# Loading and masking the mixing weights chunk by chunk in a two-layer transformer kernel

**Profiler page.** One profiled execution on the slowest core, in us unless ns is written; L12 is line 12 of the kernel. 1 busy time (PEld: TensorE's weight loads), 2 busy tenths in 40 slices (PEclk: granted clock), 3 DMA queues, 4 the chain that ended last, 5 costly groups with the idle time before them and its releaser, 6 DMA issues. The chain is left out here.

```text
span 175.8 us, 2902 instructions; the slowest of 8 cores (171.9 to 175.8 us)
## 1 busy us (share of the span) xinstructions
PE 158.9 (90%) x1029; PEld 139.4 (79%) x1029; DVE 124.9 (71%) x238; ACT 88.5 (50%) x157; POOL 63.4 (36%) x67
## 2 busy tenths in 40 slices
PE   7643999999999999999999999999999999999920
PEld 7542777799999888888888999999799888898820
DVE  0663957785877566358978765577698888999782
ACT  3602536555955735155663455422478875652511
POOL 2007329872334468144734443541230641000001
PEclk9996699999999999999999999999999999999995
DMA  4985898443065600899997545460000000100001
GB/s 144 198 179 213 213 263 242 123 180 111 9 214 178 210 0 0 185 272 234 365 347 223 178 173 179 121 183 0 0 0 2 6 0 5 59 0 0 0 0 60
DMA packets 9518, 22.28 MB, mean 127 GB/s; under 512 B 1568, under 2 KB 1952, under 8 KB 9504
## 3 DMA queue, kind: packets, MB, share of 16 engines
q1 hardware_dynamic: 9360, 22.04, 42.8%
q10 hardware_dynamic: 144, 0.07, 0.1%
HBM read 21.84 MB, written 0.26 MB: 126 GB/s over the span
## 5 line engine op out<-in xcount | busy, mean ns | idle before, releaser
L444 POOL TENSOR_TENSOR wgu_lo<-raw_gu,wgu_hi 128x512 fp32r<-128x512 f32 x18 | 29.4, 1633 | 37.3 <-ACT wgu_hi L550 37.3
L1191 PE MATMUL ring<-xT_hi,wgu_hi 128*128 128x256 f32 (+1 forms) x120 | 35.6, 318 | 0.0
L1192 PE MATMUL ring<-xT_hi,wgu_lo 128*128 128x256 f32 (+1 forms) x120 | 35.6, 318 | 0.0
L438 POOL TENSOR_TENSOR rstd<-mv,minus_half 128x1 f32<-128x1 f32 x19 | 10.8, 569 | 49.0 <-DVE mv L780 49.0
L1191 PEld LDWEIGHTS ring<-xT_hi,wgu_hi 128*128 128x128 f32 x120 | 22.8, 190 | 2.3 <-ACT xT_hi L544 0.4
L1192 PEld LDWEIGHTS ring<-xT_hi,wgu_lo 128*128 128x128 f32 x120 | 22.8, 190 | 1.8
L1195 PE MATMUL ring<-xT_lo,wgu_hi 128*128 128x256 f32 (+1 forms) x120 | 23.6, 318 | 0.0
L579 ACT CAST g_hi<-y 128x256 fp32r<-128x256 f32 (+2 forms) x17 | 8.0, 470 | 30.7 <-DVE y L933 30.6
L550 ACT CAST wgu_hi<-raw_gu 128x1024 fp32r<-128x1024 f32 x20 | 20.8, 1046 | 4.3 <-DMA raw_gu<-ffn_gu_dram 4.3
L843 DVE TENSOR_TENSOR wgu_lo<-raw_gu,wgu_hi 128x512 fp32r<-128x512 f32 x17 | 16.0, 941 | 9.2 <-ACT wgu_hi L550 9.2
L863 DVE TENSOR_TENSOR wd_lo<-raw_d,wd_hi 128x512 fp32r<-128x512 f32 x16 | 21.8, 1369 | 0.0
(11 more groups left out here) (214 smaller groups left out, 346.1 us busy)
## 6 DMA issues: line engine op xcount, KB each, us to landing
raw_gu<-ffn_gu_dram SPq DMA_DIRECT2D x22, 512.0 KB, 4.6
raw_d<-ffn_d_dram SPq DMA_DIRECT2D x22, 256.0 KB, 5.2
x<-x_in_dram SPq DMA_DIRECT2D x4, 256.0 KB, 7.2
raw_gu<-mask_dram SPq DMA_DIRECT2D x4, 256.0 KB, 6.8
raw_gu<-w_mix_dram SPq DMA_DIRECT2D x4, 256.0 KB, 10.8
raw_gu<-w_qkv_dram SPq DMA_DIRECT2D x1, 768.0 KB, 4.4
bo<-b_o_dram SPq DMA_DIRECT2D x1, 256.0 KB, 3.0
raw_gu<-w_o_dram SPq DMA_DIRECT2D x1, 256.0 KB, 4.7
```

The lines of the kernel that those rows point to most:

```text
L438: G.tensor_tensor(rstd[:, e:e + 1], mv[:, e, 1:2], minus_half[:], ALU.pow).then_inc(rstd_ready, 1)
L444: G.tensor_tensor(lo[:, 0].rearrange("p k m -> p (k m)"), raw_gu[:, r, 0:KC * P], f32(hi[:, 0].rearrange("p k m -> p (k m)")), ALU.subtrac ...
L1191: nc.tensor.matmul(dst, w[0], m[0], start=start and q == 0, stop=False)
L1192: nc.tensor.matmul(dst, w[late], m[1 - late], start=False, stop=False)
```

**Starting point.**

- time, median of 3 runs: 176.08 us (175.94 to 176.58)
- span of the profiled execution, slowest core (core 2): 175.8 us
- spans of the 8 cores: 171.9 to 175.8 us
- TensorE busy, core 2: 158.9 us (90%)
- VectorE, ScalarE, GpSimd busy, core 2: 124.9, 88.5, 63.4 us
- granted TensorE clock, core 2, 12 to 16, 16 to 20, 20 to 24 us: 0.77, 0.50, 0.87
- granted TensorE clock, core 4, same stretches: 1.00, 1.00, 1.00
- mean busy share of the DMA engines, core 2, 4 to 8, 8 to 12, 12 to 16, 16 to 20 us: 0.95, 0.88, 0.79, 0.56

**Computes.**

```python
# _layernorm: over the last axis, without affine parameters
x = x + _layernorm(attn0(_layernorm(x), weight, mask))       # changed here
x = x + _layernorm(ffn0(_layernorm(x), ...))                 # 512 -> 1376 -> 512, silu(gate) * up
x = x + _layernorm(attn1(_layernorm(x), ...))                # softmax attention, head size 128
x = x + _layernorm(ffn1(_layernorm(x), ...))                 # ternary weights, truncating quantizer

def attn0(data, weight, mask):                               # weight, mask: 512 x 512, blocks of 32 x 32
    block_mask = mask.reshape(16, 32, 16, 32).sum(axis=(1, 3)) > 0
    elem_mask = repeat(repeat(block_mask, 32, axis=0), 32, axis=1)
    return einsum('bsk,nk->bsn', data, weight * elem_mask)
```

**Change tried.** The mask and the weights of one chunk are loaded one after the other, chunk by chunk. Each mask chunk is summed, spread and compared by itself, into a part of a PSUM bank of its own. TensorE runs idle products between the mixing products (14 after the weights of chunks 0 and 2 have landed, 6 after chunks 0, 1 and 2 are masked) in place of 12 ahead of the first mixing product, and the order of the mixing products and of VectorE's work around them is another.

```diff
-WARM_UP, WARM_START, WARM_IN1, WARM_PROB, WARM_NORMS, WARM_FFN1 = 40, 12, 10, 8, 42, 4
+WARM_UP, WARM_START, WARM_LOADED, WARM_MASKED, WARM_IN1, WARM_PROB, WARM_NORMS, WARM_FFN1 = 40, 12, 14, 6, 10, 8, 42, 4
...
+        def spread_bank(k):
+            return acc[:, 2 + k % 2, k // 2 * (D // BLK):(k // 2 + 1) * (D // BLK)]
...
             for k in range(KC):
                 sp.dma_start(maskb[:, k], mask[:, k]).then_inc(mask_loaded[k], 16)
-            for k in range(KC):
                 sp.dma_start(stage[:, k], w_mix[:, k]).then_inc(mix_loaded[k], 16)
...
             def mask_chunk(k):
-                pool.wait_ge(keep_ready, k // 2 + 1)
+                pool.wait_ge(keep_ready, k + 1)
...
-            def keep_blocks(h):
-                dve.wait_ge(blk_spread, h + 1)
-                V.tensor_scalar(keep[:, 2 * h:2 * h + 2], acc[:, 2 + h, 0:2 * D // BLK].rearrange("p (k b) -> p k b", k=2),
-                                0.0, None, ALU.is_gt).then_inc(keep_ready, 1)
+            def keep_blocks(k):
+                dve.wait_ge(blk_spread, k + 1)
+                V.tensor_scalar(keep[:, k], spread_bank(k), 0.0, None, ALU.is_gt).then_inc(keep_ready, 1)
...
-            for h in range(2):
-                for k in range(*HALVES[h]):
-                    sum_blocks(k)
-            keep_blocks(0)
-            xT_low(T_IN0, 0, ring[:, 0])
-            keep_blocks(1)
-            xT_low(T_IN0, 1, ring[:, 1])
-            mix_low(0)
-            mix_low(1)
+            for k in range(2):
+                sum_blocks(k)
+                keep_blocks(k)
+                xT_low(T_IN0, k, ring[:, k])
+            for k in range(2, KC):
+                sum_blocks(k)
+                keep_blocks(k)
+                mix_low(k - 2)
             centre(2)
             mix_low(2)
             centre(3)
...
-            def spread_blocks(h):
-                pe.wait_ge(blk_summed, 2 * h + 2)
-                nc.tensor.matmul(acc[:, 2 + h, 0:2 * D // BLK], ones_blk[:],
-                                 blk_rows[:, 2 * h:2 * h + 2].rearrange("p k b -> p (k b)"), start=True,
+            def spread_blocks(k):
+                pe.wait_ge(blk_summed, k + 1)
+                nc.tensor.matmul(spread_bank(k), ones_blk[:], blk_rows[:, k], start=True,
                                  stop=True).then_inc(blk_spread, 1)
+
+            def warm_while_masked(k):
+                pe.wait_ge(mix_loaded[k], 16)
+                keep_warm(WARM_LOADED, ring[:, 2])
+                pe.wait_ge(masked, k + 1)
+                keep_warm(WARM_MASKED, ring[:, 2])
...
             spread_blocks(0)
             keep_warm(WARM_START, ring[:, 2])
             spread_blocks(1)
-            keep_warm(WARM_START, ring[:, 2])
+            warm_while_masked(0)
             mix_chunk_high(0)
+            spread_blocks(2)
+            pe.wait_ge(masked, 2)
+            keep_warm(WARM_MASKED, ring[:, 2])
             mix_chunk_high(1)
+            spread_blocks(3)
             mix_chunk_low(0)
+            mix_chunk_low(1)
+            warm_while_masked(2)
             mix_chunk_high(2)
-            mix_chunk_low(1)
+            mix_chunk_low(2)
             mix_chunk_high(3)
-            mix_chunk_low(2)
             mix_chunk_low(3)
             transpose_tile(T_IN0, 2, ring[:, 2])
             transpose_tile(T_IN0, 3, ring[:, 3])
-            pe.wait_ge(keep_ready, 2)
+            pe.wait_ge(keep_ready, KC)
             mix_tokens_high(2)
```

**Outcome.** Run time went up by 1.6%.

The changed kernel takes 179.74 us (median of 4 runs, 177.7 to 180.9) against 176.01 us (4 runs, 175.39 to 176.58) before: a ratio of 1.0164, 95% interval [1.0107, 1.0221]. It is slower, and 179.74 us lies above the predicted range of 171.0 to 174.9 us.

The account below looks back on a forecast made before the run. The prediction took the slowest core's first mixing statistics to set the end: a 20.1 us tail plus 0.6 us allowance gives 20.7 us, plus a 151.85 us remainder gives 172.6 us, range 171.0 to 174.9 us.

Parts of the forecast that it names:

- The end follows the first mixing result: A core ends 151.85 us after its first mixing result's statistics start, since TensorE has almost no idle time after it.
- The early chunks leave the path: Chunk 0 would be masked on GpSimd several microseconds earlier, so the early chunks no longer delay the first statistics.
- The tail begins behind the last load near 15.4 us: On core 2 the last load lands near 15.4 us; sum, compare, masking, rounding and products follow, giving 20.1 us.
- Products and rounding after the last masking started, 3.5 us: Tail from last masking to first statistics: masking 1.25, rounding 0.62, products with their low parts about 1.6 us.
- 0.6 us for the idle products and for cores that lose the clock: Allowance of 0.6 us for TensorE's added idle products, held short and mostly filling waits, and cores still losing the clock.
- The way to end slower that it named, 176.5 us: Last pair lands near 17 us, TensorE waiting in order loses the clock, statistics start near 24.6 us; slower overall: chance 0.05.
- The size of the gain to be had: First statistics some 3.9 us earlier on core 2, whose span was 175.8 us, but little gain on core 4.

**Why the prediction was wrong.**

The kernel became 1.64% slower by the measured ratio (medians 179.74 us and 176.01 us), because of the idle products that TensorE runs between the mixing chunks. With those alone taken out, and the new loads, the masks one by one and the new order kept, the kernel was level with the one before (ratio 0.9998, interval 0.9943 to 1.0054).

- **The end follows the first mixing result: right.** The prediction added 151.85 us to the start of the first statistics, VectorE's first work on a mixing result. After the change 20.56 + 151.85 = 172.41 us on core 0 (span 172.4 us) and 22.89 + 151.85 = 174.74 us on core 4 (174.8 us).
- **The early chunks leave the path: right, and worth nothing.** The prediction had chunk 0 masked several microseconds earlier. It was masked from 9.34 us on core 0 and 10.29 us on core 4, against 11.73 to 14.36 us on the eight cores before, but the early chunks were not what the end waited for.
- **The tail begins behind the last load near 15.4 us: the wrong gate.** On core 4 of the changed kernel only the first mask was waited for as a load (2.8 us, once), and on none of the eight cores the third or the fourth; each masking on core 4 waited for a comparison, which waits for a small product on TensorE that spreads the mask's sums. At full clock (core 0) the last masking started at 15.49 us, 1.1 us ahead of the 16.6 us that the prediction's terms give (15.4 + 0.7 + 0.5). On core 4, which had fallen to the lower clock, it started at 17.83 us.
- **Products and rounding after the last masking started, 3.5 us (1.25 + 0.62 + 1.6): too small.** It was 5.07 us, and 4.33 us without the added idle products. In TensorE's program order the products with the remainders of chunk 1, the idle products and all of chunk 2 stood ahead of chunk 3. So even without idle products the prediction's terms, 20.1 + 151.85 = 171.95 us, are 2.1 us short of the slowest span of 174.05 us that was measured without them.
- **0.6 us for the idle products and for cores that lose the clock: the step that failed most.** With and without them the slowest core's span was 176.87 us and 174.05 us on average, so they cost 2.8 us where 0.6 us was allowed. Two costs can be read in the traces. Ahead of chunk 2 they stand between a rounded chunk and its products, 0.74 us at full clock. Ahead of chunk 0 they stand, with the mixing products that they delay, ahead of the product that spreads the sums of mask 2: from the masking of chunk 1 to that of chunk 2 it took 2.24 us with them and 1.85 us without at full clock, 3.83 us and 2.42 us at the lower clock. That is 0.4 and 1.4 us, since the clock that is lost slows the idle products too, 2.04 us for twenty instead of 1.29 us. Together this is 1.1 us at full clock. At the lower clock it is 1.9 us from the masking of chunk 1 to the first statistics (10.75 us with them, 8.88 us without), as without them the clock stays low longer. The rest of the 2.8 us lies on slow cores of the changed kernel that no trace here shows. Neither place explains the loss alone: with only the twenty ahead of chunk 2 taken out the slowest core came to 176.00 us, and with only those ahead of chunks 0 and 1 taken out it came to 173.8 us in one execution and 177.1 to 177.8 us in three.
- **The way to end slower that it named, 176.5 us: half of it came.** In the traced execution of the changed kernel TensorE did work in order at the lower clock, but not behind a late last load: what stood in the order were the idle products themselves. The late load exists, too: with only the early idle products (ahead of chunks 0 and 1) taken out, one core summed its fourth mask at 17.95 us after waiting 1.18 us for it, began its statistics at 25.89 us and took 177.8 us. Whether such loads are behind the slowest cores of the changed kernel is not shown.
- **The size of the gain to be had: read from an unusual core.** The prediction took its gain of 3.9 us from a core with a span of 175.8 us. In 19 other executions of the kernel before, the slowest core averaged 174.07 us and no core passed 175.4 us. The 172.6 us was also a span, given as a time, while the time was 1.7 to 1.9 us above the slowest span in all 19.

On core 4 of the changed kernel the 512-column mixing products started 0.43 us apart at a granted clock of 0.50 and 0.23 us apart at 1.00. The Trainium skill, "TensorE: Matmul & The Clock Gate", section "Wait — 56ns, not 53.3ns?", gives 426.7 ns and 215.7 ns from start to start of a 512-column product at 1.2 and 2.4 GHz. The trace agrees with the first; at full clock its 0.23 us is some 7% longer, and the trace decides.

Why is there no gain even without the idle products? The loads in turn, put alone into the kernel before, cost 1.68% (178.81 us): masking there began only when the fourth mask was summed, at 13.7 to 15.8 us, and 31 of 32 cores had a mean clock under 0.975. In the changed kernel without idle products, where each mask is compared by itself, that loss is gone, but little more is won. At full clock the first statistics began at 19.74 us against 20.04 us on a core of the kernel before, a gain of 0.3 us, and the mean span of the cores with a mean clock of 0.985 and above was 171.54 us against 171.83 us. The maskings of chunks 1, 2 and 3 started there at 11.70, 13.55 and 15.41 us, 1.85 us apart, where GpSimd had masked four chunks in 4.96 us back to back; between them stand a sum, a spread, a comparison and the remainder of an operand, on VectorE and TensorE. And the clock was lost somewhat more often: 21 of 48 cores were under 0.975, against 46 of 152 before.

Loading all masks first in the changed kernel left it at 178.72 us, so there the order of the loads alone is not the cause. Issuing the spreading products of masks 2 and 3 earlier gave 180.13 us: TensorE then waited for mask 2 with chunk 0 unmixed, lost the clock and ran the idle products slowly. What stays open is the division of the loss between the early and the late idle products, as the kernel without the early ones took from 175.6 to 179.5 us.

**What to carry to other kernels.**

Idle products that keep TensorE's clock are instructions in an in-order queue: put them only ahead of a wait that is longer than they are at the lower clock, and ask what else stands behind them, above all a small product that another engine's chain needs. No run here tested idle products placed by this rule. That more cores keep the clock is not a gain by itself; here the share at nearly full clock rose from 11 of 48 cores without the idle products to 13 of 24 with them, and the slowest core lost 2.8 us. Before one execution's slowest core is made the base of a sum, compare its span with the spans of other executions.

**What the runs showed of the hardware.**

- A core lost its clock although idle products filled part of its gaps. On core 4 TensorE stood idle 1.36 us ahead of the first spreading product and 0.78 us ahead of the second, with twelve idle products of 0.83 us between; the granted clock was 1.00 from 8 to 12 us, 0.50 from 12 to 14 us and 1.00 again from 16 us. Core 0, with one gap of 0.98 us between 8 and 12 us, kept 1.00 in every stretch up to 100 us.
- With the idle products the stretch at the lower clock was shorter: on core 1 of the kernel without them the clock was about 0.50 from 12 to 18 us, on core 4 of the changed kernel it was 0.64 by 14 to 16 us. That core still ended 1.8 us later (174.8 against 173.0 us).
